# New written orders for all engines, and bank tables placed pass by pass, in a two-layer sequence kernel

## The chip, the cores and the metric
One core of a Trainium2 chip runs the whole kernel in one launch. The metric is the device time of one execution in microseconds; the median of three executions of the kernel before is 1910.4 us (1907.21 to 1916.88). TensorE (PE in the rows), VectorE (DVE), ScalarE (ACT), GpSimd (POOL) and the DMA queue of SyncE (SP) each run their own instruction stream and meet at semaphores.

## The reference, cut to what matters
The input is 8 sequences of 512 tokens with 128 features, f32. Each sequence passes two layers of attention-like and feed-forward blocks, each with a residual and a layer norm:
```python
x = LN(x + mamba_block(x))      # two directions of conv -> selective scan (256 channels x 16 states) -> out
                                # projection, each normed, summed; then relu feed-forward; norm
x = LN(x + glu_ffn(x))          # silu(x w1) * (x w2), 512 wide, then two gelu layers 512 -> 512, then 512 -> 128
x = LN(x + attention(x))        # 8 heads, 2 latent kv heads, causal, 512 tokens
x = LN(x + experts(x))          # 8 experts 128 -> 256 -> 128, silu gate, top 2 by softmax weights
```
The scan is `h = exp(dt*A)*h + dt*u*B`, `y = sum over states of h*C`, along the 512 tokens.

## The kernel before, in words
The work of one sequence is cut into four streams of steps:
- **u**, 64 scan units per sequence, each 128 rows (8 channels x 16 states) by 512 tokens. For a unit SyncE loads a [128, 1024] tile from DRAM into one of six ring slots (512 KB, after the scan that used the slot), ScalarE takes the exponential (`decay`, L944), VectorE multiplies by B (`drive`, L1248) and scans (L1256), GpSimd multiplies by C (L1528, one of six `hc` slots), and TensorE sums the states (`reduce`, L632, once per four units). VectorE has two u steps per unit (drive of n, then scan of n - 1), ScalarE and GpSimd one, TensorE one per four units.
- **h**, the head of the scan: transpose of x (xT), input products xi and z, convolution on VectorE (L1300), xd, the dt products (dtp) with a softplus on ScalarE. It runs one stage ahead.
- **r**, the rest of the layer stack of the sequence before: the output products mo0, mo1, their variances var0, var1, ff, mo2, var2, mo3, var3, the products a, b, g1, g2, fo, var4, then attention: q, k/v, 16 score steps s0 to s15 for the row maxima (VectorE L1397), mT, ten rounds e0 to e9 (scores, exponential at L1102, values), then ao and var5. Each varN is followed on ScalarE by logarithm and exponential (L1031, L1034) and on VectorE by the norm (L1343 or L1345).
- **x**, the experts of the sequence before that: x3/lg, then gate, up and down of each expert.
VectorE has a fifth stream, **g**, the four gatings of the scan output.

A steady pass thus holds units and heads of one sequence, the rest of the one before and the experts of the one before that. The schedule: sequence 0 with the turned weights (`TURN_ORDER`), a second pass without x, five middle passes with all streams (`for b in range(B - 3)`), a final pass without the next head, a flush of r and x, and one expert run alone.

**What sets the order.** `ORDER` holds one string per engine, and `interleave` does the next step of the stream that each letter names. No planner runs on the chip: an engine's instructions are issued in exactly that order, so an instruction that waits holds everything behind it on its engine. `ORDER` is used for the second, middle, final and flush passes, with the letters that a pass lacks left out.

**Banks.** TensorE's h, r and x products share four PSUM banks g0 to g3. `place` walks TensorE's string and gives each product the bank used longest ago; before writing, TensorE waits (`claim_of`) for the semaphore count with which the bank's last content was read. A score step takes a pair of banks, the rounds e0 to e9 the first pair, the attention output the second.

**ScalarE's tables.** `table(name)` emits an ACT_TABLE_LOAD (L921) when the set it names is not the one loaded; this is decided as the program is written, so the count follows from the order of the letters. Units, varN, the rounds and x3/lg need the logarithm-exponential set, gate steps, z and the a products SiLU, g1 and g2 GELU, dtp softplus. Copies, squares and relu need none of their own.

Of the kernel before, what the change touches and what calls it, by code (L numbers as in the profile page):

```python
# [225 lines left out]
def later(last):  # L226

    return {bank: freed and (freed[0], freed[1] if freed[2] > -2 else PER[freed[0]], freed[2] - 1) for bank, freed in last.items()}
# [4 lines left out]
        "xxxxxuxxrxxruxrxhrrxhrurhuxxhrxrrurxhrhrrurxuhhrrurruxxxrxhxhrxhuxrrxhrrrrrrurrrrrrrrrrhrhhuhrurhurxrrhrrrrrru"  # L233
        "rxru"),
    ACT=(
        "xxxuuuxxuxuxxuurruuurhuxuxrxurxhruruuuuxrrhuuhruuruuhuxuxrhruuxuxrrhuuuururururxuuuhxhruhrxuhuxrxxrurrruxxrhru"
        "ruxrrrhruxrrruuuuurrhrrhruhurhuuururrurhuurrrrruruur"),
    DVE=(
        "uxuuxxxurxuxxguuuuuuuuxuxuururxuuxuhrxuuxruuuuuuuuuhrruhuuruhuxuuxruuururuuuuxuuhgruruuuuuuruuuxuuhhuuruuxuuur"
        "uuugrhruuuuhuuxhuuxrruuxxuuruxhxruuuruxururrurruururxrrruruhrxrrurrhuuuhuhururhuruuughuuuruuuruururhruuuuruuur"  # L240
        "uuurrruuur"),
    POOL=(
        "ruuxruxrururruxxxrrruxrurxxxurrurrxxuruuuuuuuxuuuxuuuuuruxuurxxruruuxxuruuuxuxrruuxrxxururrrrxxuuurrurrruuuxru"
        "ruruuururuuurrrrrrurruxurrruururur"))
# [49 lines left out]
def two_layer_kernel(nc, a, out):  # L294

    B = a["x"].shape[0]
    with ExitStack() as ctx:
# [162 lines left out]
        def out_rows(b):  # L460
            return out[b:b + 1].rearrange("o (n p) d -> p (o n) d", p=P)
# [103 lines left out]
        def _(pe):  # L565
# [333 lines left out]
            for semaphore, count, ahead in SECOND_LAST:  # L899
                pe.wait_ge(sem[semaphore], at(ahead)(semaphore, count))  # L900
# [713 lines left out]
```

## Time and profile before
| | us |
|---|---|
| median of 3 runs | 1910.4 |
| profiled execution, its own time | 1909.5 |
| its span, first to last instruction | 1907.0 |
| mean granted TensorE clock | 0.940 |
| TensorE, VectorE, ScalarE, GpSimd busy | 1639.7, 1469.9, 1107.9, 751.4 |

Times in the rows below are counted from the span's start. The clock is a share of full speed. A bracket at the end of a row gives the idle time of the engine just before it and what ended it.

### The profile page before, as it was taken

What the parts mean: (1) busy time and instruction counts of PE and PEld (TensorE: products, weight loads), DVE (VectorE), ACT (ScalarE), POOL (GpSimd) and SP (SyncE); (2) the same over time, 40 slices, a digit from 0 to 9 for tenths busy, and PEclk for the clock granted to TensorE, in tenths of its full rate; (3) what the DMA queues carried; (4) which work ended last, traced back from release to release, by engine and by line L of the source; (5) the groups of instructions that cost most, each with busy time, mean ns of one, the idle gap of its engine ahead of it and who ended that gap; (6) DMA issues with size and microseconds to landing.
All of it is one profiled execution on the core that took longest, in us unless ns stands there. A gap on an engine that the chain in (4) does not pass through costs nothing.

```text
span 1907.0 us, 24278 instructions
## 1 busy us (share of the span) xinstructions
PE 1639.7 (86%) x8352; PEld 765.8 (40%) x8352; DVE 1469.9 (77%) x2032; ACT 1107.9 (58%) x1479; POOL 751.4 (39%) x601
## 2 busy tenths in 40 slices
PE   3533588889998999889988999989988998899888
PEld 1200134344443445344444435434534444344545
DVE  2899799679895999779995989689986989531413
ACT  3544476458854885568754885568745873352132
POOL 0455354234642454344542554345532554300002
PEclk7655799999999999999999999999999999999989
DMA  7999998667855795668764885668764895300000
GB/s 197 230 242 261 227 243 208 158 146 190 231 136 142 183 236 155 173 150 211 197 169 121 192 231 137 179 161 221 187 173 116 198 236 142 91 0 1 6 1 6
DMA packets 107885, 309.17 MB, mean 162 GB/s; under 512 B 15970, under 2 KB 32244, under 8 KB 107764
## 3 DMA queue, kind: packets, MB, share of 16 engines
q1 hardware_dynamic: 93556, 279.32, 60.4%
q10 hardware_dynamic: 14208, 28.32, 4.4%
q8 instruction: 66, 1.08, 0.3%
q14 instruction: 55, 0.45, 0.1%
HBM read 287.67 MB, written 19.92 MB: 161 GB/s over the span
## 4 chain that ended last, share of the span: by engine, by line
PE 55%; DVE 19%; DMA 11%; ACT 8%; issue 5%; SPq 2%; POOL 1%; DVEq 0%; POOLq 0%; ACTq 0%
PE ps_pair L697 20%; DMA sb_ring<-spread_dram 11%; PE ps_pair L853 10%; PE ps_pair L794 6%; DVE sb_hst L1256 6%; PE ps_pair L873 5%; PE ps_pair L782 3%; PE ps_y L632 3%; DVE sb_nmax L1397 3%; DVE sb_u L1300 2%; DVE ps_in L1248 2%; ACT sb_mix L1102 2%; PE ps_pair L650 2%; PE ps_pair L797 1%; ACT sb_g L1102 1%
## 5 line engine op out<-in xcount | busy, mean ns | idle before, releaser
L1528 POOL TENSOR_TENSOR sb_hc<-sb_hst,sb_crep 128x512 f32<-128x512 f32 x512 | 652.0, 1283 | 875.9 <-DVE sb_hst L1256 537.0
L1256 DVE TENSOR_TENSOR_SCAN sb_hst<-sb_ring,ps_in 128x512 f32<-128x512 f32 x512 | 620.7, 1212 | 16.6 <-POOL sb_hc L1528 9.5
L944 ACT ACTIVATE sb_ring<-sb_ring,sb_A 128x512 f32<-128x512 f32 x512 | 346.6, 714 | 208.7 <-DMA sb_ring<-spread_dram 145.2
L1248 DVE TENSOR_TENSOR ps_in<-sb_ring,ps_brow 128x512 f32<-128x512 f32 x512 | 354.4, 692 | 28.6 <-DMA sb_ring<-spread_dram 17.1
L921 ACT ACT_TABLE_LOAD x235 | 301.5, 1283 | 41.2 <-issue 27.0
L853 PE MATMUL ps_pair<-sb_mix,sb_ew 128*128 128x512 f32 x512 | 246.5, 618 | 2.6 <-DVE sb_g L1345 1.1
L632 PE MATMUL ps_y<-sb_hc,sb_const 128*32 128x512 f32 x1024 | 149.3, 657 | 82.0 <-POOL sb_hc L1528 64.6
L794 PE MATMUL ps_pair<-sb_g,sb_h 128*128 128x512 f32 x320 | 165.5, 641 | 26.5 <-ACT sb_g L1102 18.7
L782 PE MATMUL ps_pair<-sb_h,sb_g 128*128 128x512 f32 (+3 forms) x512 | 164.8, 452 | 13.7 <-DVE sb_nmax L1397 8.1
L853 PEld LDWEIGHTS ps_pair<-sb_mix,sb_ew 128*128 128x128 f32 x512 | 96.4, 196 | 133.8 <-issue 103.7
L1561 POOL TENSOR_TENSOR sb_mix<-sb_mix 128x512 f32<-128x512 f32 x56 | 71.2, 1272 | 155.2 <-DVE sb_mix L1473 154.8
L873 PEld LDWEIGHTS ps_pair<-sb_ew,sb_eh 128*128 128x128 f32 x1024 | 121.6, 192 | 26.1 <-issue 17.8
L873 PE MATMUL ps_pair<-sb_ew,sb_eh 128*128 128x128 f32 x1024 | 124.0, 276 | 1.3 <-DVE sb_xn L1343 0.6
L1102 ACT ACTIVATE sb_mix<-ps_pair 128x1024 f32<-128x1024 f32 x56 | 57.3, 1024 | 106.4 <-PE ps_pair L801 68.6
L697 PE MATMUL ps_pair<-sb_h,sb_h1T 128*128 128x512 f32 x256 | 115.3, 604 | 2.5 <-DVE sb_h L1365 2.5
L697 PE MATMUL ps_pair<-sb_g,sb_h2T 128*128 128x512 f32 x256 | 113.8, 598 | 0.0
L1397 DVE TENSOR_REDUCE sb_nmax<-ps_pair 128x2 f32<-128x256 f32 (+3 forms) x128 | 102.3, 815 | 11.3 <-PE ps_pair L785 10.5
L782 PEld LDWEIGHTS ps_pair<-sb_h,sb_g 128*128 128x128 f32 x512 | 82.0, 190 | 56.1 <-issue 27.6
L1465 DVE TENSOR_TENSOR sb_eh<-ps_pair,sb_ea 128x512 f32<-128x512 f32 x128 | 83.3, 681 | 25.1 <-PE ps_pair L853 23.6
L794 PEld LDWEIGHTS ps_pair<-sb_g,sb_h 128*128 128x128 f32 x320 | 56.0, 195 | 101.1 <-issue 46.6
L632 PEld LDWEIGHTS ps_y<-sb_hc,sb_const 128*32 128x32 f32 x1024 | 21.5, 112 | 176.9 <-POOL sb_hc L1528 90.4
L1136 ACT ACTIVATE sb_ea<-ps_pair 128x512 f32<-128x512 f32 x128 | 71.7, 597 | 34.6 <-PE ps_pair L853 33.3
(208 smaller groups left out, 1900.4 us busy)
## 6 DMA issues: line engine op xcount, KB each, us to landing
sb_ring<-spread_dram SPq DMA_DIRECT2D x512, 512.0 KB, 5.8
spread_dram<-sb_dd ACTq DMA_DIRECT2D x32, 512.0 KB, 5.8
sb_brep<-cut_dram ACTq DMA_DIRECT2D x16, 256.0 KB, 7.5
sb_crep<-cut_dram ACTq DMA_DIRECT2D x16, 256.0 KB, 8.7
sb_xtok<-in_L_attn_x_dram SPq DMA_DIRECT2D x8, 256.0 KB, 5.9
sb_ew<-in_L_ffn_w_dram SPq DMA_DIRECT2D x2, 1024.0 KB, 13.8
out_dram<-sb_yy ACTq DMA_DIRECT2D x8, 256.0 KB, 2.3
sb_h<-in_L_ffn_h_w_dram SPq DMA_DIRECT2D x1, 1024.0 KB, 8.4
```

What stands on the lines that cost most here:

```text
L632: ins = pe.matmul(ps_y[32 * q:32 * q + 32, :], red, hc[:, (4 * k + q) % 6, :], start=(j == 0), stop=(j == 3))
L697: ins = pe.matmul(o[:], l, r, start=(i == 0), stop=(i == len(lhs) - 1))
L782: pe.matmul(ps_pair[i % 2][:, k, 0:(t + 1) * P], qT[:, tl, r, :], kz[:, 2 * k + hf, 0:(t + 1) * P], start=True, stop=False)
L794: pe.matmul(ps_pair[0][:, hf, :], kz[:, 2 * k + hf, j * P:(j + 1) * P], qT[:, TILES[hf].index(t), :, :], start=True, stop=False)
L853: ins = pe.matmul(o[:], l, r, start=(i == 0), stop=(i == len(lhs) - 1))
L873: ins = pe.matmul(o[:, n * D:(n + 1) * D], eh[:, e % 2, c, n * P:(n + 1) * P], ew2[:, e, c, :], start=(c == 0), stop=(c == 1))
L921: act.preload_act_table_set(name)
L944: act.activation(ring[:, n % RING, 0, :], ring[:, n % RING, 0, :], ACT.Exp, scale=A[d][:, g:g + 1]).then_inc(sem["dA"], 1)
L1248: dve.tensor_tensor(ps_in[n % 2][:], ring[:, n % RING, 1, :], ps_brow[:], ALU.mult).then_inc(sem["dbu"], 1)
L1256: dve.tensor_tensor_scan(hst[:, HST_SLOT[n], :], ring[:, n % RING, 0, :], ps_in[n % 2][:], 0.0, ALU.mult, ALU.add).then_inc(sem["scan"], 1)
L1397: dve.tensor_reduce(nmax[:, tl, r, :, hf], ps_pair[i % 2][:, :, 0:(t + 1) * P], AX.X, ALU.max, negate=True).then_inc(sem["smax"], 1)
L1528: pool.tensor_tensor(hc[:, n % 6, :], hst[:, HST_SLOT[n], :], crep[n // NU][:], ALU.mult).then_inc(sem["hc"], 1)
```

## The change
It writes new strings for all four engines in `ORDER` and for TensorE, ScalarE and VectorE in `TURN_ORDER`; each letter occurs as often as before. The bank tables of the five middle passes are placed one after another, each from the waits that the pass before leaves, instead of one steady table for all five, so the four waits with which TensorE went from the second pass into the first middle one (`SECOND_LAST`) go, and `later` no longer raises the counts of the x stream. The number of sequences is now fixed by an assertion.
```diff
@@ -225,31 +225,34 @@
 
 def later(last):
 
-    return {bank: freed and (freed[0], freed[1] if freed[2] > -2 else PER[freed[0]], freed[2] - 1) for bank, freed in last.items()}
+    return {bank: freed and (freed[0], freed[1], freed[2] - 1) for bank, freed in last.items()}
+
+
+MIDDLE = 5
 
 
 ORDER = dict(
     PE=(
-        "xxxxxuxxrxxruxrxhrrxhrurhuxxhrxrrurxhrhrrurxuhhrrurruxxxrxhxhrxhuxrrxhrrrrrrurrrrrrrrrrhrhhuhrurhurxrrhrrrrrru"
-        "rxru"),
+        "xxxxxxuxrxxruxrxhrurhxrhruxrrrhxrhuxrrhxruruhxrruhrruxhrxxrxxhxhxurrxhrrrrrrrrrrrrurrrrhrxhhrhurhurrrhrrurrxrr"
+        "urur"),
     ACT=(
-        "xxxuuuxxuxuxxuurruuurhuxuxrxurxhruruuuuxrrhuuhruuruuhuxuxrhruuxuxrrhuuuururururxuuuhxhruhrxuhuxrxxrurrruxxrhru"
-        "ruxrrrhruxrrruuuuurrhrrhruhurhuuururrurhuurrrrruruur"),
+        "xxxxxuxuxxxuxuuururuuruhuruxrhuxrurhhxururuxurruuuhurxuxrhuuxurruuhuruuurruuurhuuxurhuxrhhuurrhrxruxrurrruhrxx"
+        "ruuxxrruurrrrxhrrrhrhxrhuuuururuurrruuruuuhrurruurur"),
     DVE=(
-        "uxuuxxxurxuxxguuuuuuuuxuxuururxuuxuhrxuuxruuuuuuuuuhrruhuuruhuxuuxruuururuuuuxuuhgruruuuuuuruuuxuuhhuuruuxuuur"
-        "uuugrhruuuuhuuxhuuxrruuxxuuruxhxruuuruxururrurruururxrrruruhrxrrurrhuuuhuhururhuruuughuuuruuuruururhruuuuruuur"
-        "uuurrruuur"),
+        "uxxuxxuuxguuuuuxuuurxxuxuururxuruxuhhuruuuuruuhuururuuuruuxuhxruxruuuuuuuuuuxhgruuuuuxuuhuuuuhrhruuxuurruuuuru"
+        "uxuuuuurghhxruuruuxuurrxxuuxhxuuruxururrurrurrurruhrurrxururrurhhuruurxhuruuuuruguuuuurruuuuhruruuruhuuruuuruu"
+        "uuruuruuhr"),
     POOL=(
-        "ruuxruxrururruxxxrrruxrurxxxurrurrxxuruuuuuuuxuuuxuuuuuruxuurxxruruuxxuruuuxuxrruuxrxxururrrrxxuuurrurrruuuxru"
-        "ruruuururuuurrrrrrurruxurrruururur"))
+        "xuuuxrrrrxuruuxuxuuuuxruuxuuruxxxruuxurrxuuruuuuxrxuurrxuuuurruxxuuuurruxrrxrxxuurrxxrurrrxrrrruxuruurruxrrurr"
+        "rrruruuuruuuurrruuuuuururuxurrrrur"))
 TURN_ORDER = dict(
     PE=(
-        "uttttttttththtttthhtuthuthhuuthhuuuhuhuhhthuhuhhuuhuu"),
+        "huhtttuththututthtuhtthhtuhutthuuuhtuhhuhhtuhuhtututh"),
     ACT=(
-        "utttututtutthutttttutuhtuhuuuuhtuuuhuuhhhuuhuuuututuuuuuuuuuuuuuhuuhuhuuuhhuuuhuuhuuuuhhuuuuuuuuuuuu"),
+        "uhututuuuuhuuuuuhutututttuuuuuhuuhtutttutuuuhuuthuuuuuutuutuuhuuhhthuuuuuhuhuhuuuuuutuuhtuhuuhuuhuuu"),
     DVE=(
-        "tuutuutututtuttuuhuututututhtutuuuthuuguhuuuuutuuthuuuuuuuuhhuuuuuguuuhuuuuthuhuuuuuuuuuuuuuuuuuuuuuuuguuuuuuu"
-        "hhuuuuuuuhuhuuuuuuuuuhuuuuhuuuuuhuuuuuhuuuguuuuuuuuuuuuuuu"),
+        "uutuuhuuhuguuuutuuuuuuuuhuuuuuuuuuuuuuuhttuuuutuuuuuuuguuuuuuuuttuhhtuututuuuuhtutuuuhuuuuuuhuuuhutuguuuuuuutu"
+        "uuhhuuuuutuuuuuuuhuuuuuhuguutuuuuuuuuuhuuuuuuhuhutuutuuuuh"),
     POOL=(
         "uuuuuuuuuuuuuuuuuuuuuuuuuuuuuuuuuuuuuuuuuuuuuuuuuuuuuuuuuuuuuuuu"))
 
@@ -270,9 +273,10 @@
 PROLOGUE, _after = place(section("tt" + "h" * len(ZERO), [(step, 0) for step in ZERO], TURNS), NONE)
 FIRST, _after = place(section(TURN_ORDER["PE"]), _after)
 SECOND, _after = place(section(without(ORDER["PE"], "x")), later(_after))
-SECOND_LAST = [freed for freed in _after.values() if freed]
-_, _after = place(section(ORDER["PE"]), NONE)
-BODY, _after = place(section(ORDER["PE"]), later(_after))
+BODY = []
+for _ in range(MIDDLE):
+    _tab, _after = place(section(ORDER["PE"]), later(_after))
+    BODY.append(_tab)
 FINAL, _after = place(section(final(ORDER["PE"])), later(_after))
 FLUSH, _after = place(section(without(ORDER["PE"], "ugh")), later(_after))
 TAIL, _ = place(section("x" * len(EXPERTS)), later(_after))
@@ -294,6 +298,7 @@
 def two_layer_kernel(nc, a, out):
 
     B = a["x"].shape[0]
+    assert B == MIDDLE + 3
     with ExitStack() as ctx:
         def sb(name, shape, dt=F32):
             return ctx.enter_context(nc.sbuf_tensor("sb_" + name, shape, dt))
@@ -896,11 +901,9 @@
             pe.wait_ge(w_mask, 1)
             interleave(without(ORDER["PE"], "x"), dict(u=units(at, True), r=rest(at, SECOND), h=heads(at, SECOND)))
             pe.wait_ge(w_experts, 16 * EXPERT_LOADS)
-            for semaphore, count, ahead in SECOND_LAST:
-                pe.wait_ge(sem[semaphore], at(ahead)(semaphore, count))
             for b in range(B - 3):
                 at = counts(b + 2)
-                interleave(ORDER["PE"], dict(u=units(at, True), r=rest(at, BODY), x=experts(at, BODY), h=heads(at, BODY)))
+                interleave(ORDER["PE"], dict(u=units(at, True), r=rest(at, BODY[b]), x=experts(at, BODY[b]), h=heads(at, BODY[b])))
             at = counts(B - 1)
             interleave(final(ORDER["PE"]), dict(u=units(at, True), r=rest(at, FINAL), x=experts(at, FINAL), h=heads(at, FINAL, False)))
             at = counts(B)
...
```
The same stretch of the strings with the step names written out (a slash joins two products of one step; `h-` are steps with little or nothing in them):
```
TensorE before: mo2 var2 gate4 z1 mo3 u2 var3 xd1 u3 gate5 down2 h- a0/a1 down3 b0/b1 a2/a3 u4 b2/b3 up4 dtp2 g1_0
TensorE after:  mo2 u2 var2 z1 gate4 mo3 xd1 var3 u3 gate5 a0/a1 b0/b1 a2/a3 h- down2 b2/b3 dtp2 u4 down3 g1_0
ScalarE before: mo2 up3 u12 var2 gate4 z1 mo3 u13 var3 u14 u15 u16 u17 gate5 a0/a1 b0/b1 xd1 u18 u19 h- a2/a3
ScalarE after:  mo2 u11 up3 var2 z1 u12 gate4 mo3 u13 var3 xd1 h- gate5 u14 a0/a1 u15 b0/b1 u16 down2 u17 a2/a3
ScalarE start before: x3/lg gate0 gate1 u0 u1 u2 up0 up1 u3 gate2 u4 gate3
ScalarE start after:  x3/lg gate0 gate1 up0 up1 u0 gate2 u1 gate3 down0 down1 u2
TensorE before: gate6 gate7 down4 fo down5 keep up6 xT var4 up7 xi0 u9 down6 q0/q1
TensorE after:  gate6 keep fo gate7 down4 var4 down5 up6 xT up7 xi0 down6 u9 q0/q1
TensorE end before: dtp0 u11 h- e0 u12 e1 dtp1 u13 e2 e3 ... e9 u14 ao var5 u15
TensorE end after:  h- dtp0 e0 h- u11 e1 dtp1 u12 e2 e3 ... e6 u13 e7 e8 e9 u14 ao u15 var5
ScalarE rounds before: dtp0 e0 u52 h- u53 e1 dtp1 u54 u55 u56 e2
ScalarE rounds after:  dtp0 e0 h- e1 dtp1 u48 u49 u50 u51 e2
```

## Rows read from the trace of the kernel before

**Rows 1.** The page: busy time, share of the span, instructions of each engine.
```profile
PE 1639.7 (86%) x8352; PEld 765.8 (40%) x8352; DVE 1469.9 (77%) x2032; ACT 1107.9 (58%) x1479; POOL 751.4 (39%) x601
```

**Rows 2.** Busy us (instructions) by stretch; then granted clock, DMA share, GB/s.
```profile
47.00:200.40 153.40, 62.19 (x226) 19.50 (x229) 140.33 (x174) 73.55 (x100) 81.64 (x64) 0.59 0.99 242
...
1038.20:1249.80 211.60, 197.61 (x1032) 92.36 (x1032) 182.44 (x251) 140.77 (x186) 93.68 (x74) 0.99 0.70 177
...
1663.40:1907.00 243.60, 216.90 (x1080) 116.92 (x1080) 73.39 (x149) 71.44 (x102) 23.45 (x19) 0.95 0.01 3
```

**Rows 3.** TensorE in time: start, us, what, [idle before <-releaser]; pass end.
```profile
1161.53 1.07 PE L762 MATMUL ps_pair<-sb_xn,sb_wqk 128*32 128x256 f32 x16 [0.83 <-DVE sb_u L1300]
...
1212.95 1.98 PE L794 MATMUL ps_pair<-sb_g,sb_h 128*128 128x512 f32 x4 [2.85 <-ACT sb_g L1102]
...
1242.14 1.12 PE L697 MATMUL ps_pair<-sb_yy,sb_wvo 128*128 128x512 f32 x2 [1.24 <-DVE sb_g L1408]
...
1245.63 1.12 PE L697 MATMUL ps_pair<-sb_sq,sb_const 128*128 128x512 f32 x2 [1.51 <-ACT sb_sq L1113]
...
1249.84 0.66 PE L859 MATMUL ps_pair<-sb_const,sb_mix 128*128 128x128 f32 x4 [2.08 <-DVE sb_mix L1345]
```

**Rows 4.** TensorE in time, 1280 to 1303 us, the next pass.
```profile
1286.03 1.12 PE L697 MATMUL ps_pair<-sb_sq,sb_const 128*128 128x512 f32 x2 [0.78 <-ACT sb_sq L1025]
...
1289.44 1.98 PE L650 MATMUL ps_pair<-sb_xT,sb_winz 128*128 128x512 f32 x4 [0.57 <-DVE sb_g L1343]
...
1294.07 1.12 PE L697 MATMUL ps_pair<-sb_sq,sb_const 128*128 128x512 f32 x2
1295.12 1.91 PE L650 MATMUL ps_pair<-sb_u,sb_wx 128*40 128x512 f32 x4
...
1301.57 1.88 PE L697 MATMUL ps_pair<-sb_xn,sb_w1T 128*128 128x512 f32 x4
```

**Rows 5.** ScalarE by line, one pass: count | busy us, mean ns | idle before.
```profile
L921 ACT ACT_TABLE_LOAD x32 | 41.1, 1283 | 5.2 <-issue 4.6
```

**Rows 6.** ScalarE in time, 1250 to 1305 us.
```profile
1256.92 1.95 ACT L944 ACTIVATE sb_ring<-sb_ring,sb_A 128x512 f32<-128x512 f32 x3
...
1287.25 0.69 ACT L1031 ACTIVATE sb_rstd<-ps_pair,sb_eps 128x512 f32<-128x512 f32 x1 [0.67 <-PE ps_pair L697]
...
1288.62 1.28 ACT L921 ACT_TABLE_LOAD   x1
1289.91 1.09 ACT L1136 ACTIVATE sb_ea<-ps_pair 128x512 f32<-128x512 f32 x2
1290.88 1.18 ACT L984 ACTIVATE sb_sz<-ps_pair 128x512 f32<-128x512 f32 x2
...
1293.18 0.69 ACT L1025 ACTIVATE sb_sq<-ps_pair,sb_cb 128x512 f32<-128x512 f32 x1
...
1299.61 1.28 ACT L921 ACT_TABLE_LOAD   x1
...
1302.69 0.69 ACT L1059 ACTIVATE sb_g<-ps_pair,sb_sc 128x512 f32<-128x512 f32 x1 [0.70 <-PE ps_pair L697]
```

**Rows 7.** VectorE in time, 1208 to 1250 and 1260 to 1300 us.
```profile
1225.44 0.69 DVE L1408 TENSOR_TENSOR sb_yy<-ps_pair,sb_rstd 128x512 f32<-128x512 f32 x1 [10.24 <-ACT sb_rstd L1110]
...
1241.39 0.69 DVE L1408 TENSOR_TENSOR sb_g<-ps_pair,sb_rstd 128x512 f32<-128x512 f32 x1 [5.99 <-ACT sb_rstd L1110]
...
1270.40 0.69 DVE L1473 TENSOR_TENSOR sb_mix<-ps_pair,sb_gates 128x512 f32<-128x512 f32 x1
...
1297.85 0.74 DVE L1343 SCALAR_TENSOR_TENSOR sb_xn<-ps_pair,sb_cb,sb_rstd 128x512 f32<-128x512 f32 x1
```

**Rows 8.** Second pass, in time: ScalarE, then TensorE.
```profile
214.43 0.72 ACT L944 ACTIVATE sb_ring<-sb_ring,sb_A 128x512 f32<-128x512 f32 x1 [1.50 <-DMA sb_ring<-spread_dram]
216.58 0.72 ACT L944 ACTIVATE sb_ring<-sb_ring,sb_A 128x512 f32<-128x512 f32 x1 [1.43 <-DMA sb_ring<-spread_dram]
...
259.50 2.93 PE L697 MATMUL ps_pair<-sb_h,sb_h1T 128*128 128x512 f32 x3 [2.50 <-DVE sb_h L1365]
```

More of the change, by code:

```diff
@@ L1160, in _ @@
                 at = counts(b + 2)
-                interleave(ORDER["ACT"], dict(u=units(at), r=rest(at, BODY), x=experts(at, BODY, out_rows(b)), h=heads(at, BODY)))
+                interleave(ORDER["ACT"], dict(u=units(at), r=rest(at, BODY[b]), x=experts(at, BODY[b], out_rows(b)), h=heads(at, BODY[b])))
                 table(EXP_LN)
@@ L1504, in _ @@
                 at = counts(b + 2)
-                interleave(ORDER["DVE"], dict(u=units(at, True), g=gates_of(at, True), r=rest(at, BODY), x=experts(at, BODY), h=heads(at, BODY)))
+                interleave(ORDER["DVE"], dict(u=units(at, True), g=gates_of(at, True), r=rest(at, BODY[b]), x=experts(at, BODY[b]), h=heads(at, BODY[b])))
             at = counts(B - 1)
```

## The prediction
> **What bounds the kernel now.** I read the busy times first, then the same columns by stretch, then the instructions in order of time on each engine in one middle pass. The whole run keeps TensorE busy 86% of the time, VectorE 77% and ScalarE 58% [rows 1]. By stretch there are three regimes [rows 2]. From 47 to 200 us (sequence 0) the DMA engines are full (share 0.99), so no order of the engines helps much there. A middle pass lasts 211.6 us with the DMA share at 0.70, and TensorE is busy for 197.6 us of it, at a granted clock of 0.99, practically all of the 2.4 GHz level: a pass is TensorE's own work plus the 14 us or so in which it stands. VectorE has 29 us spare and ScalarE 71 us. The tail from 1663 us on is TensorE work too (216.9 of 243.6 us). So the question of this change is only what becomes of TensorE's stands, and each of those is a wait for one link of a chain through ScalarE or VectorE. The large ones are [rows 3]: 2.85 us before the fourth attention round, and 1.24, 1.51 and 2.08 us at the end of the pass, where the attention output, the square, the variance and the norm follow each other with one unit reduction (1.04 us) as cover. 0.83 us stand before the second query product, which waits for the convolution to free its bank, and 0.78 and 0.57 us stand before var2 and z1 [rows 4].
>
> **The banks.** Placed pass by pass, the five middle tables come out equal to each other, since each placement starts from the same list of banks, and the first of them is the old steady table except where the new order itself changes it. The four waits dropped after the second pass (residual 2, exponential 10, root 6, attention output 2) precede the norm that the next step waits for anyway, so I take 0; they could at most have held TensorE for the 2.08 us stand that is there in every pass [rows 3], once.
>
> **The orders: ScalarE.** Walking the new ScalarE string, with `table()` emitting a load at each change of set, a middle pass has 38 table loads where the old string has 32, as the trace shows (x32) [rows 5]. At 1.283 us each that is 7.7 us more on an engine with 71 us spare: nothing by the totals. What counts is where they fall. Old: fourth gate pair, SiLU of z, SiLU of u, square, all under one load. New: z and u, load, decay 12, load, gate pair. That is 2 x 1.283 + 0.72 = 3.3 us more ahead of the square of mo3. Old: the a products' SiLUs directly behind gate pair 5, under the same load. New: gate pair, load, decay 14, load, a. Another 3.3 us. And decays 0 to 2, which the old order does in one row right after gate 1 [rows 6], are now single, each behind its own gate pair.
>
> **TensorE, walked through one pass.** I take the pass that begins at 1249.84 and put the new strings to the durations of [rows 3 to 7]; a one-product step is 0.88 us, a two-product step 1.8, an L632 reduction 1.0.
> (a) Start. ScalarE: decay 0 ends at 1257.6, load, gate 2 to 1260.6, load, decay 1 at 1262.6, load, gate 3 to 1265.0, load, decay 2 at 1267.0 (old 1258.9) [rows 6]. VectorE wants decay 2 at 1265.0, stands 2.0, and evicts down0 at 1272.5 instead of 1271.1 [rows 7]. var0 takes that bank; TensorE is there at 1271.7: +0.85.
> (b) Reduction 2 is now between mo2 and var2, and covers the 0.78 us that TensorE waits for the square [rows 4]: -0.78.
> (c) From the logarithm of var2 to the end of mo3's square ScalarE took 6.6 us (1287.25 to 1293.87) [rows 6] and takes 9.9. TensorE has between var2 and var3 now z1, gate 4, mo3 and xd1 (1.84) where it had gate 4, z1, mo3 and a reduction (1.0) [rows 4]. It had 0.2 us to spare there; 3.3 - 0.84 leaves about 2.5, and var2 starts 0.2 later: +2.6.
> (d) Norm 4 ended 4.5 us behind the start of var3 [rows 4, 7]; with VectorE idle by then it takes 4.0. Behind var3 TensorE had xd1, a reduction, gate 5 and down2, 6.5 us; it now has a reduction and half of gate 5 before a bank that waits for norm 4: +1.1.
> (e) The SiLU of a0 ends 3.3 us later for the second load pair; b0 and b1 (1.8) are now ahead of a2, which takes a0's bank: +1.2.
> (f) Decays 15 to 17 and two loads (4.7 us) are between the SiLUs of a1 and a2; TensorE has a2, a3, down2 and b2 in that time, and b3 takes a2's bank: +1.6.
> (g) The small stands of the old pass in this stretch go: -0.46.
> (h) Later: gate 7 has left the group gate 6, gate 7, down4 and stands behind fo, with down4 and var4 only ahead of the next bank that needs its SiLU: +0.8 at down5, +0.6 at up7, +0.3 at the second query product, against 0.83 and 0.14 of now: +0.7.
> (i) Attention rounds: decays are five units later relative to the rounds, so the ring load that ended the wait of 2.85 us is there in time; the softplus and its two loads are still there. The gap shrinks to 1.6, one reduction less has been done by then, and the wait before round 1 grows: -0.6 in all.
> The end of the pass is unchanged: reduction 15 moves from behind var5 to ahead of it, 1.51 + 2.08 stays 3.6 us.
> Sum: 0.85 - 0.78 + 2.6 + 1.1 + 1.2 + 1.6 - 0.46 + 0.7 - 0.6 = +6.2 us a pass. VectorE's moves are covered: the 10.24 and 5.99 us that it stands before the two attention outputs [rows 7] each take in three more unit steps (2.8 us), and no output waits for them. If that cover were gone, the 2.8 us would stand on TensorE's path once or twice a pass. GpSimd is busy 94 of 211.6 us [rows 2] and keeps its sequence. If the cover in (c) to (f) were there after all, these four cost 0 and the pass is 0.3 faster; if each of the three added pairs of loads with a decay is exposed whole, they cost 9.9 instead of 6.5, and the pass +9.6.
>
> **The other stretches.** Five middle passes: +31. The last full pass has the same start and the same a stretch, but no query-side head: +5.5. Flush: only gate 5's wait for norm 4 counts there, +0.7. The last expert run is the same. Sequence 0: 13 table loads in both orders and a full DMA queue: 0. I allow 3 either way, from the DMA-ended stands of 1.4 and 1.5 us on ScalarE just behind it [rows 8]. Second pass: ring loads come every 2.2 us, ScalarE does one decay fewer before the squares of mo0 and mo1 (six, not seven), -2.2; var2 to var3 +0.9; VectorE has six unit steps fewer before b2/b3, whose late end now costs TensorE 2.50 [rows 8], -2.5. About -4, bounds -8 and +3. In all 31 + 5.5 + 0.7 - 4 = +33. The profiled execution took 1909.5 us (its span is 1907.0), 0.9 under the median, so 1943.
>
> **A rule of the skill.** The load rows are 1.283 us, and the next ACTIVATE starts 0.01 us behind the end of the one at 1288.62 [rows 6]: there is no further cost in them. The Trainium skill (ScalarE: Activation LUTs, What ACT_TABLE_LOAD costs) has the same 1283 ns and adds a drain of 1380 ns, 2.66 us a switch. By that page each pair of loads in (c) to (f) would cost 2.8 more. The trace disagrees with the drain, as far as loads that follow and precede running work go.
>
> **Rivals.**
> 1. *The loads are hidden and the covers work* (faster). For it: ScalarE has 71 us spare, and it stands up to 2.5 us for TensorE at several places, where it can catch up. Against: in (c) it did not stand at all between 1288 and 1302. Then (b) and (i) remain, and half of the small stands: -2.5 x 6 - 5 = -20: 1890.
> 2. *Half hidden* (no change). Only (c) is exposed, and the second pass gives back: +1 x 6 - 5: 1911.
> 3. *The forecast* (slower): the load pairs between var2 and b3 decide. The turning point is 3 us of cover on TensorE in each of the two places; it has 0.2 and about 1.
> 4. *Each switch costs more than its row*, if a set's load had a further 1.4 us behind it where ScalarE comes from an eviction: 2.8 more in each of two places, +5.5 x 6: 1976. Against: no row has such a gap. The page above is the one that says so.
> 5. *The bank tables matter by themselves*: nothing in the tables, 0.
>
> **Numbers.** Forecast 0.62, rival 1 0.22, rival 2 0.12, rival 4 0.04. Slower 0.66, same 0.12, faster 0.22; about 0.5%, or 9.6 us, is what a measurement of this kernel tells from no change. The range of 80% reaches from 1897 (most of rival 2, a part of 1) to 1960 (the upper bound of a pass, +9.6 x 6 = 58, less 8). The forecast's own range is 1924 to 1960.
>
> **What would show it.** 272 table loads in place of 235 (one more in the second pass, six in each of six). A middle pass of about 217.8 us with TensorE's busy time unchanged at 197. Stands of 2 to 3 us before var3 and of 1 to 2 us before the second half of gate 5, before a2 and before b3, ended by the square, by norm 4 and by the SiLU at L1059; VectorE's stands of 10.24 and 5.99 us down to about 7 and 3. It is wrong if ScalarE's square of mo3 ends before TensorE reaches var3, or if passes are 211 us or shorter.

## The result, and the profile after

| | before | after |
|---|---|---|
| median (range, runs) | 1912.5 (1907.2 to 1916.9, 4) | 1936.0 (1934.4 to 1938.9, 4) |
| ratio to before, 95% interval | | 1.011 [1.0084, 1.0136] |
| profiled execution, its span | 1909.5, 1907.0 | 1938.9, 1937.1 |

The changed kernel is 1.1% slower by the ratio; the medians lie 23.5 us apart. The ratios leave out executions more than 1.5% above the fastest one of the same kernel, which here takes two runs out of experiment 3 and none elsewhere. The forecast was 1943 in a range of 1897 to 1960. The profiled executions lie 29.4 us apart, one at the fast end of its kernel's runs and the other at the slow end, so the terms below add up to more than the medians show.

The page's busy times (instructions behind the x), and the group of table loads:
```profile
PE 1651.1 (85%) x8312; PEld 772.9 (40%) x8352; DVE 1461.4 (75%) x2032; ACT 1153.7 (60%) x1516; POOL 746.2 (39%) x601
...
L924 ACT ACT_TABLE_LOAD x272 | 349.0, 1283 | 24.5 <-issue 12.5
```
TensorE is busy 11.4 us longer than in [rows 1], with the same products to do. The trace after lacks 40 of the 8352 matmul records (8312), so the true difference is somewhat larger. The 272 loads are the number forecast, and each costs what it did [rows 5].

Both kernels by stretch, each cut where TensorE starts the transposes of a new pass (step x3/lg), the second pass where VectorE starts its first scan. The first number is the length, the first of the engines' is TensorE's busy time, and the column behind POOL is the granted clock. After: second pass, two of the five middle passes, last pass, flush and tail.
```profile
core 0: us, PE busy (x) PEld busy (x) DVE busy (x) ACT busy (x) POOL busy (x), PEclk, DMA share, GB/s
202.50:394.06 191.56, 159.64 (x823) 66.83 (x829) 156.59 (x195) 118.14 (x157) 82.70 (x66) 0.95 0.85 210
...
611.21:829.15 217.94, 200.84 (x1027) 93.66 (x1033) 180.72 (x250) 148.28 (x192) 92.80 (x74) 0.98 0.70 173
829.15:1044.93 215.78, 197.79 (x1027) 92.59 (x1032) 180.71 (x250) 148.10 (x192) 92.83 (x74) 0.99 0.70 174
...
1478.60:1695.73 217.13, 196.17 (x1016) 91.85 (x1021) 175.19 (x241) 134.86 (x177) 93.95 (x75) 0.96 0.63 158
1695.73:1937.10 241.37, 216.67 (x1071) 117.62 (x1072) 72.28 (x147) 71.63 (x102) 22.16 (x18) 0.94 0.01 3
```
Before, at the same cuts: second pass, last pass, flush and tail (a middle pass is in [rows 2]).
```profile
200.40:402.46 202.06, 164.14 (x828) 68.06 (x821) 158.05 (x195) 117.99 (x156) 82.03 (x65) 0.92 0.82 198
...
1461.49:1667.83 206.34, 190.25 (x1021) 89.46 (x1021) 176.94 (x241) 127.07 (x171) 94.96 (x75) 0.99 0.69 167
1667.83:1907.00 239.17, 215.03 (x1076) 116.71 (x1072) 72.23 (x147) 71.44 (x102) 22.19 (x18) 0.95 0.01 3
```
The length less TensorE's busy time is what TensorE stood. That splits every difference in two: stands, which the written order makes, and busy time, which changes with the clock, since the products are the same. One correction is needed: each pass of the trace after lacks 5 records of one product of the attention rounds (15 of 20 are there), and the holes that they leave, 0.3 us a pass, count as stands below. Over the five middle passes 1.5 us thus belong to the busy time. The five middle passes are 1059.0 us with 990.1 busy before and 1084.5 with 996.4 after.

| after less before, us | forecast | measured | of it stands | of it busy time |
|---|---|---|---|---|
| start and sequence 0 | 0 | +2.1 | | |
| second pass | -4 | -10.5 | -6.0 | -4.5 |
| five middle passes | +31 | +25.5 | +19.2 | +6.3 |
| last pass | +5.5 | +10.8 | +4.9 | +5.9 |
| flush and tail | +0.7 | +2.2 | +0.6 | +1.6 |
| span | +33 | +30.1 | | |

That the second part is the clock can be read inside the kernel after. The profile shows the clock at the 1.2 GHz level for 3.4 us of the middle pass that is busy for 197.79 us, and for 10.2 us of the one that is busy for 200.84: 6.8 us more at the lower level, 3.05 us more busy, about half. Over the five middle passes the lower level holds for 20.4 us before and 33.5 after; half of these 13.1 us more is an estimate of 6.6, against 6.3 measured and 7.8 with the missing records.

TensorE in one middle pass after, 850 to 897 us (the bracket is the stand and what ended it):
```profile
853.89 1.09 PE L702 MATMUL ps_pair<-sb_sq,sb_const 128*128 128x512 f32 x2 [1.27 <-DVE sb_mix L1476]
...
868.22 1.13 PE L702 MATMUL ps_pair<-sb_sq,sb_const 128*128 128x512 f32 x2
...
879.29 1.12 PE L702 MATMUL ps_pair<-sb_sq,sb_const 128*128 128x512 f32 x2 [2.12 <-ACT sb_sq L1028]
...
883.35 1.12 PE L858 MATMUL ps_pair<-sb_mix,sb_ew 128*128 128x512 f32 x2 [0.88 <-DVE sb_xn L1346]
...
889.26 1.98 PE L702 MATMUL ps_pair<-sb_xn,sb_w1T 128*128 128x512 f32 x4 [1.35 <-ACT sb_g L1062]
...
895.10 1.13 PE L702 MATMUL ps_pair<-sb_xn,sb_w2T 128*128 128x512 f32 x2 [1.21 <-ACT sb_g L1062]
```
These are var0, var2 (without a stand now, where [rows 4] has 0.78), var3, the second half of gate 5, a2 and b3. Their releasers are the ones that the steps (a) and (c) to (f) named. ScalarE in front of var3:
```profile
869.45 0.69 ACT L1034 ACTIVATE sb_rstd<-ps_pair,sb_eps 128x512 f32<-128x512 f32 x1 [0.82 <-PE ps_pair L702]
...
870.82 1.28 ACT L924 ACT_TABLE_LOAD   x1
872.11 1.08 ACT L987 ACTIVATE sb_sz<-ps_pair 128x512 f32<-128x512 f32 x2
873.08 1.15 ACT L990 ACTIVATE sb_u<-sb_u 128x512 f32<-128x512 f32 x2
874.25 1.28 ACT L924 ACT_TABLE_LOAD   x1
875.54 0.72 ACT L947 ACTIVATE sb_ring<-sb_ring,sb_A 128x512 f32<-128x512 f32 x1
876.29 1.28 ACT L924 ACT_TABLE_LOAD   x1
877.58 1.08 ACT L1139 ACTIVATE sb_ea<-ps_pair 128x512 f32<-128x512 f32 x2
878.55 0.69 ACT L1028 ACTIVATE sb_sq<-ps_pair,sb_cb 128x512 f32<-128x512 f32 x1
```
Behind the logarithm of var2 at 869.45 no bracket follows: ScalarE works without a pause from there to the end of mo3's square, 9.8 us. In [rows 6] the same way takes 6.6 us, with one load; the forecast had 9.9.

The end of the same pass on TensorE, and VectorE's waits for decay 2 and ahead of the two attention outputs:
```profile
1038.08 1.13 PE L702 MATMUL ps_pair<-sb_yy,sb_wvo 128*128 128x512 f32 x2 [1.25 <-DVE sb_g L1411]
...
1041.58 1.12 PE L702 MATMUL ps_pair<-sb_sq,sb_const 128*128 128x512 f32 x2 [0.52 <-ACT sb_sq L1116]
1044.93 0.66 PE L864 MATMUL ps_pair<-sb_const,sb_mix 128*128 128x128 f32 x4 [2.23 <-DVE sb_mix L1348]
```
```profile
848.23 1.22 DVE L1259 TENSOR_TENSOR_SCAN sb_hst<-sb_ring,ps_in 128x512 f32<-128x512 f32 x1 [2.25 <-ACT sb_ring L947]
...
1020.70 0.69 DVE L1411 TENSOR_TENSOR sb_yy<-ps_pair,sb_rstd 128x512 f32<-128x512 f32 x1 [2.75 <-ACT sb_rstd L1113]
...
1037.34 0.69 DVE L1411 TENSOR_TENSOR sb_g<-ps_pair,sb_rstd 128x512 f32<-128x512 f32 x1 [1.63 <-ACT sb_rstd L1113]
```
The stands of 1.51 and 2.08 us of [rows 3] are 0.52 and 2.23. VectorE's 10.24 and 5.99 us of [rows 7] are 2.75 and 1.63, further down than the 7 and 3 forecast, and still nothing of TensorE waits for them longer than before (1.25 against 1.24).

### The profile page after: what moved, and what is told of

Read it like the earlier page. It is cut to its first block, busy times and chain, and to the rows that moved or that the text cites. A ratio compares the mean times of both kernels' runs of the same rounds, so it can differ in the third digit from the quotient of the medians.

```text
span 1937.1 us, 24265 instructions
## 1 busy us (share of the span) xinstructions
PE 1651.1 (85%) x8312; PEld 772.9 (40%) x8352; DVE 1461.4 (75%) x2032; ACT 1153.7 (60%) x1516; POOL 746.2 (39%) x601
## 4 chain that ended last, share of the span: by engine, by line
PE 55%; ACT 20%; DVE 12%; issue 6%; DMA 6%; SPq 0%; ACTq 0%; DVEq 0%; POOLq 0%; POOL 0%
PE ps_pair L702 17%; PE ps_pair L858 10%; PE ps_pair L799 7%; ACT L924 7%; PE ps_pair L787 6%; DVE sb_hst L1259 6%; DMA sb_ring<-spread_dram 5%; PE ps_pair L878 4%; PE ps_y L637 3%; ACT sb_ring L947 3%; PE ps_pair L655 3%; ACT sb_mix L1105 2%; PE ps_pair L802 1%; ACT sb_ea L1139 1%; DVE ps_in L1251 1%
## 5 line engine op out<-in xcount | busy, mean ns | idle before, releaser
L858 PE MATMUL ps_pair<-sb_mix,sb_ew 128*128 128x512 f32 x512 | 258.9, 643 | 11.5 <-DVE sb_xn L1346 3.5
L1476 DVE TENSOR_TENSOR sb_mix<-ps_pair,sb_gates 128x512 f32<-128x512 f32 x64 | 43.6, 682 | 45.9 <-PE ps_pair L878 45.7
```

The source lines that it names most:

```text
L858: ins = pe.matmul(o[:], l, r, start=(i == 0), stop=(i == len(lhs) - 1))
```

## The experiments

Every kernel was timed beside the kernel before on one chip, but not all experiments on the same one: across experiments the ratios compare, not the medians. "Pass" is the length of a middle pass by the same cuts. In the short diffs the strings are given as steps in their order, for ScalarE unless said otherwise; `u12` is decay 12.

**1. Group the loads again.** Two moves on ScalarE in the kernel after: decay 12 behind mo3's square, so that z, u and gate 4 share a load, and decay 14 behind the SiLUs of a0 and a1.
```diff
- var2 z1 u12 gate4 mo3 u13 var3 xd1 gate5 u14 a0/a1 u15
+ var2 z1 gate4 mo3 u12 u13 var3 xd1 gate5 a0/a1 u14 u15
```


> The changed kernel with two letters moved in ScalarE's string: decay 12 from between z1 and gate 4 to behind mo3's square, decay 14 from between gate 5 and a0/a1 to behind a0/a1. Two of the added pairs of table loads go, 24 loads in six passes (272 to about 248). Theory L (the added loads between var2 and b3 are what costs): the stands before var3 (2.1), gate 5 (0.9), a2 (1.35) and b3 (1.2) shrink from 5.6 us a pass to about 1, six passes, so 1936 - 27 = about 1909, a middle pass about 212.5. Rival C (the pass end and TensorE's clock cost, not the loads): at most 1 us a pass, so 1930 or more. Rival P (the new places of the units on VectorE and TensorE cost, whatever ScalarE does): 1936 unchanged.

Measured: 1916.2 (1915.7 to 1917.7, 6 runs), ratio 1.0035 [1.0018, 1.0052]; passes 214.0, 212.8, 214.0, 213.6, 213.8. The stands before var3 and a2 are gone, the one before gate 5 has shrunk to 0.26 us, and the one of 1.21 us before b3 has become one of 1.39 before down2, behind VectorE. So two moved letters of 650 carry 0.75 of a per cent, about two thirds of the loss. They change two things at once, the loads and the place of two decays; experiments 2 and 7 separate these.

**2. The other way round.** The same two pairs of loads put into the kernel before.
```diff
- gate4 z1 mo3 u13 ... u17 gate5 a0/a1
+ gate4 u13 z1 mo3 ... gate5 u17 a0/a1
```


> The kernel before with two letters moved in ScalarE's string: decay 13 to between gate 4 and z1, decay 17 to between gate 5 and a0/a1, so each place gets one more pair of table loads; everything else is the kernel before. Theory L: the square of mo3 comes 3.3 us later with 0.2 us to spare, +3.1, and the SiLUs of a about 1 more, so +4 us a pass in six full passes, some also in the second: 1911 + 25 = about 1936, with a stand of about 3 us before var3. Rival C: 1911 unchanged, as the pass end is the old one. Rival P: 1911 unchanged.

Measured: 1946.6 (1940.7 to 1952.5, 5 runs), ratio 1.0197 [1.0173, 1.022]; 259 loads; passes 217.6 to 219.1 but one of 216.0. TensorE before var3, and ScalarE before it:
```profile
884.81 1.12 PE L683 MATMUL ps_pair<-sb_sq,sb_const 128*128 128x512 f32 x2 [2.96 <-ACT sb_sq L1011]
```
```profile
877.63 1.08 ACT L1122 ACTIVATE sb_ea<-ps_pair 128x512 f32<-128x512 f32 x2
878.73 1.28 ACT L907 ACT_TABLE_LOAD   x1
880.02 0.72 ACT L930 ACTIVATE sb_ring<-sb_ring,sb_A 128x512 f32<-128x512 f32 x1
880.76 1.28 ACT L907 ACT_TABLE_LOAD   x1
```
Two loads and a decay are 2 x 1.28 + 0.72 = 3.3 us, TensorE stands 2.96 where it stood not at all: the pair is exposed whole but for 0.3 us of cover. The second pair, around decay 17, is covered: from var3 to 963 us TensorE stands nowhere for more than 0.12 us, where about 1 us was expected. In this order TensorE has down2, down3 and two b products to do between gate 5 and a2. So 12 of these 24 loads cost TensorE nothing in this pass. The kernel before suffers from it even more than the kernel after does, and more than both theories said. Stands make 2.6 to 3.1 us a pass of it; the rest is the clock: the lower level holds for 54.6 us of the five middle passes, against 20.4.

That also prices the drain of the fourth rival. The stand matches the rows of the loads with nothing behind them. The Trainium skill (ScalarE: Activation LUTs, What ACT_TABLE_LOAD costs) adds about 1380 ns of drain to each switch, by which the stand would be an estimated 5.7 us; this trace does not agree.

**3. The last reduction behind var5 again**, on TensorE in the kernel after.
```diff
- ... ao reduce15 var5
+ ... ao var5 reduce15
```


> The changed kernel with one letter moved in TensorE's string: the last reduction (15) behind var5 again, as in the kernel before, instead of ahead of it. My prediction took this for neutral (1.51 + 2.08 us of stand either way), which is theory L: 1936 unchanged. Rival C: with the reduction ahead, TensorE does one product of 0.9 us between two stands, and the records show the clock at the 1.2 GHz level for 3 to 7 us behind each middle pass's end and 13 us behind the last; with it back the clock falls for 3 us or not at all, 1 to 2 us a pass and 4 to 5 at the last: about 1926.

Measured: 1946.8 (1918.2 to 1947.9, 6 runs), ratio 1.013 [1.0077, 1.0184]. The runs fall into two groups, 1918.2 and 1924.8 at a mean clock of 0.949 and 0.947, and four of 1946.6 to 1947.9 at 0.932 to 0.934. Its ratio is taken over two runs of each group and lies between them, so it stands for neither. The profile is of the second group. The end of a pass in it, and the stretch behind:
```profile
1044.56 1.12 PE L688 MATMUL ps_pair<-sb_sq,sb_const 128*128 128x512 f32 x2 [1.52 <-ACT sb_sq L1102]
...
1049.01 0.99 PE L850 MATMUL ps_pair<-sb_const,sb_mix 128*128 128x128 f32 x4 [2.33 <-DVE sb_mix L1334]
```
```profile
1049.00:1056.00 7.00, 6.99 (x18) 4.41 (x19) 5.40 (x18) 3.30 (x5) 0.00 (x0) 0.51 0.23 44
```
The stands are again those of the kernel before, 1.52 and 2.33, and the norm (L1334) takes 1.79 us again, of which more below. The spread of 30 us in one and the same kernel is more than any theory's distance. In the profile the lower level follows the end of every middle pass for 6.8 us. Why the executions split into two groups stays open, and the effect of this move on the time is inconclusive.

**4. The new strings in the second pass alone**, the kernel before elsewhere.
```diff
-SECOND, _after = place(section(without(ORDER["PE"], "x")), later(_after))
+SECOND, _after = place(section(without(ORDER2["PE"], "x")), later(_after))
```


> The kernel before with the new strings in the second pass alone (old strings in sequence 0, the middle passes, the last pass and the flush). The profiles have the second pass at 202.1 us before and 191.6 after, where I had predicted 4 less. If the gain is the new order's own: 1911 - 10 = about 1901, and no added loads elsewhere. If it is only time moved (the next pass gives it back, or it hangs on the new order of sequence 0): 1908 to 1911.

Measured: 1903.6 (1897.5 to 1911.1, 12 runs), ratio 0.9966 [0.9951, 0.9982].
```profile
198.80:390.30 191.50, 159.58 (x829) 66.15 (x821) 156.57 (x195) 118.62 (x157) 82.31 (x65) 0.95 0.86 210
```
The second pass is as short as in the kernel after, busy time and stands alike. Its gain is the new strings' own and is not given back: 6.7 us remain by the medians.

**5. The bank tables alone**: the code after with every string of before.
```diff
-ORDER, TURN_ORDER: the new strings
+ORDER, TURN_ORDER: the old strings
```


> The changed kernel with all the old strings: what is left of the change is the bank tables placed pass by pass and the four dropped waits. My prediction: 0, so 1911 within 0.3%, 235 table loads. Rival (the tables matter by themselves): up to the 2.1 us stand at the one place where the waits were, 1909.

Measured: 1913.2 (1908.1 to 1919.2, 12 runs), ratio 1.001 [0.9994, 1.0027]. Rival 5 holds: the tables change nothing that can be measured. Its last pass matters further down:
```profile
1461.30:1670.50 209.20, 194.59 (x1015) 91.77 (x1020) 177.25 (x241) 127.11 (x171) 95.01 (x75) 0.97 0.67 165
```

**6. The new strings of sequence 0 alone.**
```diff
-TURN_ORDER = dict(...)   # old
+TURN_ORDER = dict(...)   # new
```


> The changed kernel with the old ORDER and the new TURN_ORDER: sequence 0 alone is new. My prediction: 0, between 3 less and 3 more. The profiles say +2: the first scan starts at 48.9 instead of 47.0 us and the 64 scans take 153.6 instead of 153.4, so 1913. If the second pass's gain hangs on it: about 1905.

Measured: 1916.4 (1908.2 to 1921.3, 12 runs), ratio 1.0016 [0.9999, 1.0033], no change by the bound of 0.5%.

**7. The kernel after without the loads, decays left where they are.** The gates of experts 4 and 5 are evicted with a plain copy, which needs no table, and the load is not asked for; this leaves their SiLU out.
```diff
-                        table(SILU)
+                        if e not in (4, 5):
+                            table(SILU)
...
-            act.activation(ea[:, i % 4, :], full(...)[:], ACT.Silu
+            act.activation(ea[:, i % 4, :], full(...)[:], ACT.Copy if e in (4, 5) else ACT.Silu
```


> The changed kernel, its strings untouched, but the gate activations of experts 4 and 5 are copies instead of SiLUs (that part of the computation is changed), so ScalarE needs no table for them and the two added pairs of loads between var2 and b3 are not emitted, while decays 12 and 14 stay where they are. Theory L (the loads make the delay): the square of mo3 comes 2.6 us earlier, the stand of 2.1 us before var3 goes, those before gate 5, a2 and b3 shrink by half or more: 1936 - 20 = about 1916, as with the letters moved. Rival D (what hurts is that a decay stands at that place, for instance because its ring tile is late): a decay is 0.7 us of the 3.3, so 1931 or more.

Measured: 1911.0 (1903.4 to 1914.1, 12 runs), ratio 0.9986 [0.9972, 1.0]; 246 loads; passes 212.3 to 213.9. TensorE at var3:
```profile
869.73 1.12 PE L688 MATMUL ps_pair<-sb_sq,sb_const 128*128 128x512 f32 x2 [0.68 <-ACT sb_sq L1014]
```
2.12 us have become 0.68, and the stands before gate 5 and a2 are 0.24 and none. The decays are still where the new order put them, so the loads and not the decays' place make 1.44 of the 2.12 us: with 26 loads fewer the whole kernel takes as long as the one before. The 1.21 us before b3 and the 1.27 before var0 remain, as do the loads and the late decay 2 in front of them. Against experiment 1 the middle passes are nearly the same (1066.1 us against 1068.2); what is better is the second pass, 191.0 us against 196.2.

**8. Decays 1 and 2 directly behind decay 0**, on top of experiment 1.
```diff
- gate0 gate1 u0 gate2 u1 gate3 u2
+ gate0 gate1 u0 u1 u2 gate2 gate3
```


> As e1_groups, and in ScalarE's string decays 1 and 2 directly behind decay 0, ahead of gate pair 2, nearly as in the kernel before: two more pairs of loads go in each full pass. Theory L: the stand of 1.27 us before var0, which I traced to decay 2 being late for VectorE, goes: 6 x 1.0, and some of the clock with it: 1916 - 8 = about 1908. If that stand has another cause (VectorE's own order): 1916 unchanged; if the late gate pairs 2 and 3 now hold TensorE: 1916 or more.

Measured: 1903.1 (1895.5 to 1908.0, 8 runs), ratio 0.9953 [0.993, 0.9976]; 236 loads; passes 210.9 to 212.3. At var0 nothing is left of the 1.27 us:
```profile
844.34 1.02 PE L688 MATMUL ps_pair<-sb_sq,sb_const 128*128 128x512 f32 x2
```
VectorE's stand of 2.25 us for decay 2 is gone too. Step (a) is shown as a chain: decay 2 late, VectorE stands, its eviction of a bank is late and TensorE with it. The move takes 12 loads out as well, so loads and places are not told apart here. With this the new order, less four misplaced decays, beats the kernel before.

**9. The same, with the second pass left as in the kernel after.**
```diff
 SECOND: ORDER2 = the new strings untouched; all other passes: as in 8
```


> The kernel of e8 (decays 1 and 2 behind decay 0, decay 12 behind mo3's square, decay 14 behind a0/a1's gates) in the middle passes, the last pass and the flush; the untouched new strings in the second pass. 236 table loads. Theory L (what the second pass lost in e8, 195.5 us against 191.6 in the kernel after, is the moved decays): second pass 191 to 192, the rest as e8, total 1903.1 - 3.9 = 1899. Rival S (the second pass starts from a state that e8 improves, and the middle passes behind it give the gain back): total as e8, 1903.

Measured: 1900.7 (1896.9 to 1903.4, 6 runs), ratio 0.9945 [0.9924, 0.9966].
```profile
819.50:1030.30 210.80, 197.60 (x1027) 92.44 (x1032) 180.82 (x250) 140.33 (x186) 92.80 (x74) 0.99 0.71 178
1451.70:1661.10 209.40, 193.27 (x1015) 90.45 (x1020) 175.28 (x241) 127.27 (x171) 93.97 (x75) 0.98 0.67 164
```
The second pass is back from 195.5 to 192.4. As a total it cannot be told from experiment 8, whose interval covers it. It is the fastest of all kernels here, 0.55% under the kernel before, and in its middle pass TensorE stands 13.2 us, against 13.5 to 14.0 in the kernel before by the same cuts. Much of the gain is the second pass all the same: experiment 4 has no other new strings, and its interval, 0.9951 to 0.9982, overlaps this one. By the profiles the five middle passes are 2.4 us shorter than before (1056.6 against 1059.0), and the last pass is 3.1 longer.

**10. Group further**: dtp3 ahead of decays 26 and 27, gate 6 ahead of 35 and 36, gate 7 ahead of 38.
```diff
- g1_3 u26 u27 dtp3 u28 ... u35 u36 gate6 u37 fo keep u38 gate7
+ g1_3 dtp3 u26 u27 u28 ... gate6 u35 u36 u37 fo keep gate7 u38
```


> As e9, and three more moves of ScalarE in the same passes: dtp3 ahead of decays 26 and 27, expert gate 6 ahead of decays 35 and 36, gate 7 ahead of decay 38; 224 table loads instead of 236, two fewer in each middle pass. Theory L (loads on ScalarE delay TensorE wherever the written order puts a reduction's operand behind them): about 1.3 us a load, 2 a pass over six passes, so up to 15 us less than e9: 1884 to 1894. Rival H (in this stretch no TensorE instruction waits for ScalarE, so the loads are hidden): within 2 us of e9, 1899. Rival D (the decays that are moved back become late for the scan and its reduction): above e9 by 1 us a pass or more, 1905.

Measured: 1907.8 (1903.3 to 1914.7, 12 runs), ratio 0.9977 [0.9962, 0.9993], 224 loads; passes 211.8 to 213.5. Twelve loads fewer and not faster, rather 0.3% slower than experiment 9 (the intervals just overlap, 0.9962 and 0.9966): rival D. The row that is new on TensorE, and ScalarE shortly before:
```profile
921.63 1.06 PE L628 MATMUL ps_y<-sb_hc,sb_const 128*32 128x512 f32 x8 [0.84 <-POOL sb_hc L1522]
```
```profile
918.80 0.72 ACT L938 ACTIVATE sb_ring<-sb_ring,sb_A 128x512 f32<-128x512 f32 x1 [2.21 <-DMA sb_ring<-spread_dram]
```
ScalarE waits 1.25 and 2.21 us for the ring's loads in places where it waited 0 and 0.66 us in experiment 9, and the reduction behind scan and GpSimd is late by 0.84, which is new. That the late ring loads make it late is an argument from these rows. For the saved loads TensorE gets little: the stand before down5 shrinks from 0.71 to 0.20 us, the one before up7 grows from 0.34 to 0.68. In sum it stands 13.95 us in most passes, where it stood 13.2.

**11. As 9, with the old strings in the last pass and the flush**; **12. the kernel after, with the same.**
```diff
-FINAL, _after = place(section(final(ORDER["PE"])), later(_after))
+FINAL, _after = place(section(final(ORDER3["PE"])), later(_after))   # ORDER3: the old strings
```


> As e9, with the strings of the kernel before in the last pass and the flush. Theory O (the new written order makes the last pass longer by itself: it was 206.3 us before, 210.9 in e8): last pass back to 206 to 207, total 1899 - 4.5 = 1894.5. Rival C (the last pass is longer because of the stretches at the lower clock that follow a pass end, wherever its own instructions stand): last pass stays at 210 to 211, total 1899.

> The kernel after, with the strings of the kernel before in the last pass and the flush alone: it prices the last pass by itself, which was sized at +5.5 us in the prediction and measured +10.8. 266 table loads. Theory O (the order's own instructions and stands make it): last pass 206 to 207 instead of 217.1, flush and tail as before (239.2), total 1936.0 - 10.8 - 2.2 = 1923. Rival C (about 5 us of it are the order's, the rest is clock after the pass ends, which stays): last pass about 212, total 1930.

Measured: 11 takes 1903.0 (1897.0 to 1905.4, 9 runs), ratio 0.9949 [0.9931, 0.9966]; 12 takes 1928.3 (1924.5 to 1932.0, 6 runs), ratio 1.0093 [1.0069, 1.0116]. The last pass of 12:
```profile
1474.70:1684.00 209.30, 194.62 (x1016) 91.74 (x1021) 177.20 (x241) 127.09 (x171) 95.00 (x75) 0.97 0.66 164
```
In 11 the last pass is 210.4 us, against 209.4 in 9: rival C, nothing gained. In 12 it is 209.3 against 217.1, between the two theories. With the same old strings the kernel before has 206.3 us and 190.25 busy, experiments 5 and 12 have 209.2 and 209.3 and 194.6 busy, while the stands are 16.1, 14.6 and 14.7. The old strings have 190.5 and 190.0 us of busy time there in experiments 4 and 6. So some 4.4 us of busy time come and go with the execution and not with the order. Of the +10.8 us in the last pass, the order has the stands (21.0 in the kernel after against 14.7 here), and about 4.4 of the 5.9 us of busy time appear without it.

## Why the prediction was right, and which steps were off

The direction and its mechanism were right: loads of tables on a half-idle ScalarE, put between TensorE's waits. Rivals 1 and 2 (loads hidden, wholly or but for (c)) fall by experiments 1 and 7, rival 4 (a further drain) by experiment 2, and rival 5 holds by experiment 5.

Step by step, for the middle pass from 829 us, and what ended each wait as named:

| step | forecast | measured | shown by |
|---|---|---|---|
| (a) var0, decay 2 late | +0.85 | +1.27 | experiment 8 takes it away |
| (b) reduction 2 as cover | -0.78 | -0.78 | the row at 868.22 |
| (c) var3, square of mo3 late | +2.6 | +2.12 | 1, 2 and 7 |
| (d) gate 5, norm 4 | +1.1 | +0.88 | 1 and 7 (0.26 and 0.24 left) |
| (e) a2 | +1.2 | +1.35 | 1 and 7 |
| (f) b3 | +1.6 | +1.21 | releaser only; stays in 7, goes to down2 in 1 |
| (h) down5, up7, query product | +0.7 | +0.1 | not tried |
| (i) attention rounds | -0.6 | about -0.8 | not tried |
| end of the pass | 0 | -0.8 to -1.1 | only read from the rows |
| all stands, with (g) and smaller ones | +6.2 | +4.2 here, +3.8 mean of five, 0.3 of each from missing records | length less busy time |

- **The end of the pass was mis-sized.** I wrote that reduction 15 ahead of var5 instead of behind it leaves 1.51 + 2.08 at 3.6 us. It is 0.52 + 2.23 = 2.75. The reduction ahead covers the wait for the square (1.51 - 0.52 = 1.0, its own length), as it had covered a part of the wait for the norm before. But that wait grows by only 0.15 us and not by 1.0, because the norm itself, an instruction of VectorE, became shorter:
```profile
1248.24 1.54 DVE L1345 TENSOR_TENSOR sb_mix<-sb_res,sb_rstd 128x512 f32<-128x512 f32 x1 [0.34 <-ACT sb_rstd L1034]
...
1247.97 1.26 POOL L1528 TENSOR_TENSOR sb_hc<-sb_hst,sb_crep 128x512 f32<-128x512 f32 x1 [0.57 <-DVE sb_hst L1256]
```
```profile
1044.19 0.69 DVE L1348 TENSOR_TENSOR sb_mix<-sb_res,sb_rstd 128x512 f32<-128x512 f32 x1 [1.60 <-ACT sb_rstd L1037]
...
1042.67 1.26 POOL L1531 TENSOR_TENSOR sb_hc<-sb_hst,sb_crep 128x512 f32<-128x512 f32 x1 [0.70 <-DVE sb_hst L1259]
```
Before, the norm runs at the same time as one of GpSimd's products and takes 1.54 us; after, that product has ended and the norm takes 0.69. The 0.85 us between them are what the sum lacked. Experiment 3 has the product beside the norm again, 1.50 to 1.79 us of norm and the old stands.
- **(h) was mis-sized** by 0.6: down5 stands 0.72 and up7 0.34, where I had 0.8 and 0.6, and the second query product does not stand at all, where I had 0.3.
- **(i)**: the stand of 2.85 us became 1.20, and 0.31 and 0.56 us are new before rounds 0 and 1. The size came out near, but no run separates the causes.
- **GpSimd's sequence.** I wrote that it keeps its sequence. It does not: its string is new too, and its first instructions other than scan products come behind 16 of these and not behind 8. No run here prices that alone.
- **The clock was not in the sum.** I wrote that TensorE's busy time stays at 197. It does so in two middle passes, at nearly 198, and is 199 to 201 in three. Middle and last passes together have 12.2 us more of it. This error has the other sign than those in the stands, and the forecast of +31 came close to +25.5 in part by that luck: +19.2 of stands where I had 31, and +6.3 that I did not have (+17.7 and +7.8 with the missing records put right).
- **Second pass**: forecast -4, measured -10.5. The stands gave 6.0 of it (the one of [rows 8] is gone, and 6.06 us before its first variance became 2.81), which is inside the bound of -8. The other 4.5 are the clock, 17.5 us at the lower level instead of 31.5.
- **Last pass**: forecast +5.5, its stands +4.9; what was missing is the busy time, most of which comes without the order as well (experiments 5 and 12).
- **VectorE's cover** held, though less of it was left than forecast. A stand of 6.45 us that ends at 1005.50, waiting for a decay, is new and was not foreseen; nothing on TensorE waits for it.

## What to carry to other kernels

Where one engine with spare time feeds another one without, price an order by the gaps between that engine's deliveries, not by its total: of 37 more table loads, 24 in two places made most of the loss. The loads at the second of these places cost nothing when they were put into the kernel before (experiment 2), where other products cover them, and taking away 12 loads that both kernels have gained nothing in experiment 10. In these runs grouping calls by their table paid where a delivery waited behind a load, and not where the decays moved for it came late. The Trainium skill (ScalarE: Activation LUTs, Table sets: the hidden batching unit) says to batch activation calls by set and names no exception: by that, experiment 10, with 224 loads, should be the fastest kernel. Experiments 1 and 8 agree with it, experiment 10 does not. And add to the price of a new stand on TensorE what the clock takes behind it, as a spread of some microseconds in both directions rather than as a term.

## What the runs showed of the hardware that was not expected

TensorE's clock is part of such a sum even where TensorE stands for only 6 to 10% of a pass. In the kernel after, GpSimd's product ends a stand of 4.70 us at the end of the last pass:
```profile
1693.86 1.94 PE L637 MATMUL ps_y<-sb_hc,sb_const 128*32 128x512 f32 x8 [4.70 <-POOL sb_hc L1531]
...
1698.20 2.05 PE L858 MATMUL ps_pair<-sb_mix,sb_ew 128*128 128x512 f32 x2
```
```profile
1693.90:1704.00 10.10, 10.10 (x27) 5.14 (x28) 4.91 (x17) 3.60 (x6) 0.00 (x0) 0.50 0.00 0
```
TensorE works through the 10.1 us behind it without a gap at a granted clock of 0.50, the 1.2 GHz level: the pair at 1698.20 takes 2.05 us where the same form took 1.12 at 883.35. About half of the 10.1 us, some 5, is thus lost beside the 4.70. The new order did not bring that stand, though. The kernel before has it in the same place, and there the clock is back sooner:
```profile
1665.96 1.93 PE L632 MATMUL ps_y<-sb_hc,sb_const 128*32 128x512 f32 x8 [4.56 <-POOL sb_hc L1528]
```
```profile
1665.50:1668.90 3.40, 2.94 (x14) 1.28 (x14) 0.90 (x2) 0.00 (x0) 0.41 (x1) 0.50 0.00 0
1668.90:1676.00 7.10, 7.10 (x24) 3.65 (x23) 5.41 (x19) 4.17 (x7) 0.00 (x0) 1.00 0.00 0
```
The lower level lasts 3.4 us around the end of that stand before, 10.2 us in experiments 5, 9 and 12, whose stands there are as long, and 13.7 us after. At the ends of the middle passes, where two stands of 0.5 and 2.2 us lie within 7 us, the lower level followed for 3.4 us in two cases and 6.8 in three, in one and the same execution. Experiment 3 has it at 6.8 behind every end of a middle pass and shows two groups of times 22 to 30 us apart. What decides between them was not found, and no experiment here sets the clock alone.

VectorE's norm ahead of the experts (`sb_mix<-sb_res,sb_rstd`) takes 0.69 us when GpSimd stands and 1.50 to 1.79 us when GpSimd's product runs for 0.96 to 1.24 us of it. This holds for all 24 of them in the traces before, after and of experiment 3. The scans beside GpSimd's products keep their 1.2 us.
